# Attention with relative positions: one head's rounding moved behind the next step, and the last pair's weights loaded first

**Profiler page.** How to read it: one execution, slowest core, us unless ns; L and a number is a source line. 1 busy time by engine, 2 the same in 40 slices (tenths; PEclk the granted TensorE clock), 3 DMA queues, 4 the chain that set the end, 5 groups by cost and what they waited for, 6 DMA issues and landing times.

```text
span 3978.9 us, 48167 instructions
## 1 busy us (share of the span) xinstructions
PE 3855.5 (97%) x17552; PEld 2554.3 (64%) x17552; DVE 2007.5 (50%) x2704; ACT 1849.8 (46%) x1908; POOL 1619.6 (41%) x675
## 2 busy tenths in 40 slices
PE   6999999999995999999999999999999999989999
PEld 5888889889884455555555555555555555548887
DVE  5222222222213666666666666666666666654332
ACT  3211211211213666666666666666666666641111
POOL 1000000000000676677777777667777777750000
PEclk9999999999996999999999999999999999999999
DMA  5333333333236778877777777887877777735554
GB/s 206 106 137 139 109 136 134 115 130 136 101 115 155 150 176 175 172 176 176 172 175 172 171 170 174 175 173 170 177 178 170 174 171 173 168 109 189 192 190 158
DMA packets 522534, 631.46 MB, mean 159 GB/s; under 512 B 291772, under 2 KB 344380, under 8 KB 516600
## 3 DMA queue, kind: packets, MB, share of 16 engines
q1 hardware_dynamic: 500928, 603.39, 59.3%
q10 hardware_dynamic: 21432, 25.81, 2.7%
HBM read 362.48 MB, written 277.59 MB: 161 GB/s over the span
## 4 chain that ended last, share of the span: by engine, by line
PE 49%; ACT 9%; DMA 5%; issue 4%; DVE 1%; ACTq 0%; SPq 0%; POOL 0%; DVEq 0%; POOLq 0%
PE ps_s L1056 13%; PE ps_o L1070 10%; PE ps_y L1211 10%; PE aux L1018 10%; DMA den_d<-den 4%; ACT prob L791 4%; ACT shared L734 3%; PE ps_s L1038 3%; ACT offs L707 1%; PE aux L1089 1%; PE aux L999 1%; PE aux L1000 1%; DMA q_pair<-q_lo_d 0%; ACT den L749 0%; DMA offs<-proj_w_t 0%
## 5 line engine op out<-in xcount | busy, mean ns | idle before, releaser
L689 POOL TENSOR_TENSOR prob_sum<-prob_sum,prob 128x1024 f32<-128x1024 f32 x570 | 1379.9, 2446 | 242.0 <-ACT prob L791 241.9
L873 DVE TENSOR_REDUCE half_max<-aux 128x1 f32<-128x512 f32 x1504 | 1037.6, 691 | 526.6 <-PE aux L1018 523.1
L791 ACT ACTIVATE prob<-ps_s 128x1024 f32<-128x1024 f32 x768 | 777.1, 1025 | 681.4 <-PE ps_s L1056 647.2
L1070 PE MATMUL ps_o<-prob,v 128*64 128x512 f32 x3072 | 743.6, 605 | 0.0
L1018 PE MATMUL aux<-shared 128*128 128x512 f32 x1504 | 653.7, 435 | 2.0 <-DVE half_max L873 1.9
L1018 PEld LDWEIGHTS aux<-shared 128*128 128x128 f32 x1504 | 281.0, 187 | 332.8 <-issue 246.6
L1056 PE MATMUL ps_s<-q_pair,k_crossed 128*128 128x512 f32 x1536 | 492.4, 402 | 0.0
L670 POOL MEMSET offs<- 128x128 f32 x1 | 0.2, 205 | 1197.0 <-POOLq L67 1197.0
L1056 PE MATMUL ps_s<-q_biased,k_biased 128*128 128x512 f32 x1536 | 481.0, 394 | 0.0
L347 PE MATMUL ps_qkv<-x_hi,w_hi 128*128 128x512 f32 x1152 | 449.8, 390 | 9.6 <-issue 9.2
L347 PE MATMUL ps_qkv<-x_hi,w_lo 128*128 128x512 f32 x1152 | 449.0, 390 | 0.0
(11 more groups left out here) (85 smaller groups left out, 4086.2 us busy)
## 6 DMA issues: line engine op xcount, KB each, us to landing
q_hi_d<-out_slots SPq DMA_DIRECT2D x96, 256.0 KB, 2.1
q_lo_d<-out_slots SPq DMA_DIRECT2D x96, 256.0 KB, 2.3
k_hi_d<-out_slots SPq DMA_DIRECT2D x96, 256.0 KB, 2.1
k_lo_d<-out_slots SPq DMA_DIRECT2D x96, 256.0 KB, 2.3
v_d<-out_slots SPq DMA_DIRECT2D x128, 192.0 KB, 2.1
q_pair<-q_hi_d SPq DMA_DIRECT2D x48, 512.0 KB, 5.0
q_pair<-q_lo_d SPq DMA_DIRECT2D x48, 512.0 KB, 6.7
shared<-q_hi_d SPq DMA_DIRECT2D x48, 512.0 KB, 14.3
```

The source lines that it names most:

```text
L689: nc.gpsimd.tensor_tensor(prob_sum[:, e, :], prob_sum[:, e, :], prob[:, e, kb % SLOTS, :], ALU.add).then_inc(sums[e], 1)
L791: nc.scalar.activation(prob[:, e, kb % SLOTS, :], ps_s[:, e, :], ACT.Exp).then_inc(exp_done, 1)
L873: nc.vector.reduce_max(half_max[:, t:t + 1], aux[:, BANK[t] * HALF:(BANK[t] + 1) * HALF], AX_X).then_inc(max_done, 1)
L1070: mm = nc.tensor.matmul(ps_o[own[e], cols], v[s][:, kb, own[e]], prob[:, e, kb % SLOTS, cols], start=(kb == 0), stop=(kb == KB - 1))
```

**Starting point.**

- median of 3 runs: 3984.16 us (3983.45 to 3984.23)
- the profiled execution: time, span: 3980.85 us, 3978.9 us
- TensorE (matmul) busy: 3855.5 us, 97%
- VectorE busy: 2007.5 us, 50%
- ScalarE busy: 1849.8 us, 46%
- GpSimd busy: 1619.6 us, 41%
- rounding of w's high rows on ScalarE: 96 instructions, median 2034 ns
- granted TensorE clock, mean: 0.99

**Task.**

```python
# x: (8, 32, 32, 768); 12 heads of 64; H = W = 32, L = 1024
h = group_norm(x, groups=32)
qkv = h.reshape(8, L, 768) @ qkv_w.T + qkv_b          # then q, k, v: (8, 12, L, 64)
rel_h_attn = einsum('bnhwc,hkc->bnhwk', q5, rel_h)    # q5: q as (8, 12, 32, 32, 64)
rel_w_attn = einsum('bnhwc,wkc->bnhwk', q5, rel_w)
bias = (rel_h_attn[..., :, None] + rel_w_attn[..., None, :]).reshape(8, 12, L, L)
scores = einsum('bnqd,bnkd->bnqk', q, k) * 64 ** -0.5 + bias
out = einsum('bnqk,bnkd->bnqd', softmax(scores), v)   # then back to (8, L, 768)
return x + (out @ proj_w.T + proj_b)
```

**Patch.**

- `w_high(n + 2)`, which rounds w's high rows of both heads behind step 6, is called for head 0 behind step 6 and for head 1 behind step 7. TensorE's first tile of a head waits for that head's rounding alone.
- In the last pair, five of the six weight blocks are loaded ahead of the biases, the attention output and the residual (before: four, behind them). The fifth buffer is v's. The sixth block is loaded once the first is split (before: the fifth and sixth, behind the first and second).
- The splits of the last pair get a table: the weights in steps 2 to 5, and the attention output in steps 4 to 7 (before: one of each in every step, ScalarE from step 1, VectorE from step 2). On ScalarE they come behind the request for the denominators.
- The order of matmuls within a step is written as one table with places between halves of scores; places, banks and their order come out as before.

```diff
-        TILE_AT = (((0, 0), (1, 1), (2, 0), (3, 1), (4, 0), (5, 1)),
-                   ((0, 0), (1, 1), (3, 1)),
-                   ((1, 1), (3, 1), (5, 1)),
-                   ((1, 1), (3, 1), (5, 1)),
-                   ((0, 0), (1, 1), (2, 0), (3, 1), (4, 0), (5, 1)),
-                   ((0, 0), (1, 1), (2, 0), (3, 1), (4, 0), (5, 1)),
-                   ((0, 0), (1, 1), (2, 0), (3, 1), (4, 0)),
-                   ())
-        OFFS_AT = ((1, 2), (2, 0), (2, 4), (3, 3))
-        PER_STEP = [len(at) for at in TILE_AT]
+
+        FILL = (((0, 't0'), (2, 't1'), (4, 't0'), (6, 't1'), (8, 't0'), (9, 't1')),
+                ((0, 't0'), (2, 't1'), (4, 'c0'), (6, 't1')),
+                ((0, 'c1'), (2, 't1'), (6, 't1'), (8, 'c2'), (9, 't1')),
+                ((2, 't1'), (6, 't1'), (6, 'c3'), (9, 't1')),
+                ((0, 't0'), (2, 't1'), (4, 't0'), (6, 't1'), (8, 't0'), (9, 't1')),
+                ((0, 't0'), (2, 't1'), (4, 't0'), (6, 't1'), (8, 't0'), (9, 't1')),
+                ((0, 't0'), (2, 't1'), (4, 't0'), (6, 't1'), (8, 't0')), ())
+        PER_STEP = [sum(what[0] == "t" for _, what in fill) for fill in FILL]
         FIRST_TILE = [sum(PER_STEP[:kb]) for kb in range(KB + 1)]
-        BANK = [bank for at in TILE_AT for _, bank in at]
+        BANK = [int(what[1]) for fill in FILL for _, what in fill if what[0] == "t"]
+
+        WP_AT = ((), (), (0, 1), (2, 3), (4,), (5,), (), ())
+        FIRST_AT = ((), (), (), (), (0, 1), (2,), (3, 4), (5,))
+        BEHIND_DEN = 9
+
+        BEHIND_OFFS = {15: 3}
+        BEFORE_OFFS = {0: 6, 1: None, 2: None, 3: None}
...
-        wp_slots = [offs[:, 0, 0:C], offs[:, 1, 0:C], offs_low[:, 0, 0:C], offs_low[:, 1, 0:C]]
+        wp_slots = [offs[:, 0, 0:C], offs[:, 1, 0:C], offs_low[:, 0, 0:C], offs_low[:, 1, 0:C],
+                    v[0][:, :, :].rearrange("p k d -> p (k d)")[:, 0:C]]
...
                 if more:
                     store_h(n + 2, s, 0)
+                if n == NIT - 1:
+                    sp.wait_ge(pv_done, KB * n)
+                    for k in range(5):
+                        load_wp(k)
+                    sp.wait_ge(o_stored, 16 * (NIT - 3))
+                    out_first.load(sp)
+                if more:
                     shift_h(n + 2, s, 0)
...
                 if n == NIT - 1:
-                    sp.wait_ge(o_stored, 16 * (NIT - 3))
-                    sp.wait_ge(pv_done, KB * n)
-                    out_first.load(sp)
-                    for k in range(4):
-                        load_wp(k)
-                    for k in range(4, CB):
-                        sp.wait_ge(wp_lo_done, k - 3)
-                        load_wp(k)
+                    sp.wait_ge(wp_lo_done, 1)
+                    load_wp(5)
                 if before(n, NIT - 1):
...
-            def w_high(n, s):
+            def w_high(n, s, heads=(0, 1)):
 
                 act.wait_ge(w_in, 32 * n + 16)
                 if positive(n - 1):
                     act.wait_ge(tile_done, TILES * (n - 1))
-                for e in range(2):
+                for e in heads:
                     nc.scalar.activation(by_row(q_max[s][w_rows, e, :]), w_raw[:, e], ACT.Identity).then_inc(w_hi_done, 1)
...
                     if kb == 2 and more:
                         copy_offs(n + 2, 2)
-                    if n == NIT - 1 and 0 < kb < KB - 1:
-                        copy_wp(kb - 1)
-                        out_first.split_hi(act, kb - 1)
                     if kb == 2 and positive(n):
                         load_denominators(n - 1)
                     if kb == 5 and before(n, NIT - 1):
                         copy_q(n + 1, 1 - s, (i + 1) % 3)
                     if kb == 6 and more:
-                        w_high(n + 2, s)
+                        w_high(n + 2, s, (0,))
+                    if kb == 7 and more:
+                        w_high(n + 2, s, (1,))
+                    if n == NIT - 1:
+                        for k in WP_AT[kb]:
+                            copy_wp(k)
+                        for k in FIRST_AT[kb]:
+                            out_first.split_hi(act, k)
...
                     if last and kb > 0:
                         last_sum(kb)
-                        if kb > 1:
-                            split_wp(kb - 2)
-                            out_first.split_lo(dve, kb - 2)
+                        for k in WP_AT[kb]:
+                            split_wp(k)
+                        for k in FIRST_AT[kb]:
+                            out_first.split_lo(dve, k)
...
                 if t == 0:
                     pe.wait_ge(max_in, MAX_IN * (n + 1))
-                    pe.wait_ge(w_hi_done, 2 * (n + 1))
+                if t % (2 * KB) == 0:
+                    pe.wait_ge(w_hi_done, 2 * n + e + 1)
+                if t == 0:
                     pe.wait_ge(max_t_done, n)
...
-                if t == FIRST_TILE[2] and positive(n - 1):
+                if t == BEHIND_DEN and positive(n - 1):
                     pe.wait_ge(den_out, n - 1)
-                if t == FIRST_TILE[4] and before(n, NIT - 1):
-                    pe.wait_ge(offs_out, 8 * (n + 2))
-                    pe.wait_ge(h_lo_out, 4 * (n + 2))
+                if t in BEHIND_OFFS and before(n, NIT - 1):
+                    pe.wait_ge(offs_out, 8 * (n + 1) + 2 * BEHIND_OFFS[t] + 2)
+                    pe.wait_ge(h_lo_out, 4 * (n + 1) + BEHIND_OFFS[t] + 1)
```

More of the change, by code:

```diff
@@ L454, in attend @@
             sem(n) for n in ("tile_done", "max_done", "max_ready", "max_t_ps", "max_t_done"))
-        wp_in = [sem(f"wp_in{i}") for i in range(4)]
+        wp_in = [sem(f"wp_in{i}") for i in range(5)]
         wp_hi_done, wp_lo_done = sem("wp_hi_done"), sem("wp_lo_done")
@@ L583, in load_wp @@
             def load_wp(k):
-                sp.dma_start(wp_slots[k % 4], proj_w_t[k * P:(k + 1) * P, :]).then_inc(wp_in[k % 4], 16)
+                sp.dma_start(wp_slots[k % 5], proj_w_t[k * P:(k + 1) * P, :]).then_inc(wp_in[k % 5], 16)
             sp.wait_ge(memsets, 1)
@@ L741, in copy_wp @@
                     act.wait_ge(w_lo_done, 4 * NIT)
-                act.wait_ge(wp_in[k % 4], 16 * (k // 4 + 1))
-                nc.scalar.activation(wp_hi[:, k, :], wp_slots[k % 4], ACT.Identity).then_inc(wp_hi_done, 1)
+                act.wait_ge(wp_in[k % 5], 16 * (k // 5 + 1))
+                nc.scalar.activation(wp_hi[:, k, :], wp_slots[k % 5], ACT.Identity).then_inc(wp_hi_done, 1)
             def copy_denominators(n):
@@ L799, in pair @@
                     exp(n, kb, 0)
-                    if kb in (1, 3) and more:
-                        copy_offs(n + 2, 0 if kb == 1 else 3)
+                    if kb == 1 and more:
+                        copy_offs(n + 2, 0)
+                    if kb == 3 and more:
+                        copy_offs(n + 2, 3)
                     if kb == 5 and positive(n):
@@ L864, in split_wp @@
                 dve.wait_ge(wp_hi_done, k + 1)
-                nc.vector.tensor_tensor(wp_lo[:, k, :], wp_slots[k % 4], words(wp_hi[:, k, :]),
+                nc.vector.tensor_tensor(wp_lo[:, k, :], wp_slots[k % 5], words(wp_hi[:, k, :]),
                                         ALU.subtract).then_inc(wp_lo_done, 1)
@@ L921, in pair, with tiles, low, offs_rest @@
                 last = isinstance(n, int) and n == NIT - 1
-                def tiles(first, end):
+                t = 0
+                def tiles(count):
+                    nonlocal t
                     if before(n, NIT - 1):
-                        for t in range(first, end):
+                        for _ in range(count):
                             row_max(n + 1, t)
+                            t += 1
+                def low(e, half):
+                    if before(n, NIT - 1):
+                        w_low(n + 1, 1 - i % 2, e, half)
+                def offs_rest(c):
+                    if more:
+                        h_low(n + 2, c)
                 for kb in range(KB):
-                    first, end = FIRST_TILE[kb], FIRST_TILE[kb + 1]
-                    low = lambda e, half: w_low(n + 1, 1 - i % 2, e, half) if before(n, NIT - 1) else None
                     if kb == 0:
-                        tiles(first, first + 5)
+                        tiles(5)
                         low(0, 0)
-                        tiles(first + 5, end)
+                        tiles(1)
                     elif kb == 1:
[L936 to L939, removed]
+                        tiles(2)
+                        offs_rest(0)
+                        tiles(1)
                         low(0, 1)
@@ L942, in pair @@
                     elif kb == 2:
[L943 to L946, removed]
+                        tiles(1)
+                        offs_rest(1)
+                        tiles(1)
                         low(1, 1)
-                        tiles(first + 2, end)
-                        if more:
-                            h_low(n + 2, 2)
+                        tiles(1)
```

(51 more changed lines are left out.)

**Estimate beforehand.** The prediction took TensorE, nearly always busy through the 48 pairs, to set the end. From 3984 us it subtracted 23 us for the common pairs and 9 us for the last pair: 3952 us, range 3940 to 3969.

**Effect.** The kernel now needs 0.63% less time.

| | before | after |
|---|---|---|
| median of 4 runs each | 3983.8 us | 3958.94 us (3955.86 to 3960.18) |
| ratio, 95% interval | | 0.9937 (0.992 to 0.9954) |
| the profiled execution: time, span | 3980.85 us, 3978.9 us | 3960.18 us, 3958.4 us |
| first exponential of the first pair, from the span's start | 1298.9 us | 1299.4 us |
| 46 pairs that round ahead, first exponential to first exponential | 2184.2 us | 2168.2 us |

The kernel is 24.9 us faster, 0.63%. The lower five lines are differences between start times in the two timelines. In the profiled execution the 46 pairs give 16.0 us, 0.35 us each, and the last pair 6.6 us; 2.2 us come back elsewhere.

A forecast was written before the change was run, and what follows sets the result against it.

The forecast's parts named there:

- a forecast of 0.50 us: End of a common pair: with one head's rounding behind step 6, TensorE's idle wait for step 7's second exponential goes, 0.50 us.
- the rounding behind step 7 would give nothing back: Behind step 7: the other 2.0 us rounding ends near 2437.2, before the next exponential due near 2438.1, so no loss.
- 0.50 x 46 = 23 us: Common pairs: the 0.50 us saved in each of the 46 pairs that round ahead, 23 us in all.
- The last pair was forecast at 9 us: Last pair: weights loaded first take away most of about 10 us of TensorE idle time; counted as 9 us.
- The wait for the first weight: Last pair: TensorE's 6.90 us idle for the weight queued behind two large loads should mostly go with weights first.
- the wait for the denominators: Last pair: the wait for stored denominators, now before the weights' copies in a shorter step, may keep 2 us.
- the other 3.23 us: Last pair: TensorE's idle time behind VectorE's last low part, 3.23 us, counted in the about 10 us mostly to go.
- The strongest way to the other side: Rounding behind step 7, or loads, delay next exponentials 1.1 us: net loss 0.6 us per pair, 4003 us; slower 0.04.

**Why the prediction was right, and where its terms were off.**

**The main cause.** ScalarE rounded two heads' rows, 4.0 us, in front of step 7's exponentials, and TensorE, which could not begin the next pair before they were done, idled about 0.5 us in every pair. With one head's rounding put behind step 7, where ScalarE had 2.28 us to spare, that wait is gone. It was shown both ways. The split alone, on the old kernel, gave 19.6 us (3961.92 us against 3981.53 us); the new kernel with the two roundings put together again kept 7.3 us only (3974.19 us). The median pair went from 47.38 us to 46.95 us with the change, and to 46.83 us where a second wait was taken away too. That is 0.55 us at most, against a forecast of 0.50 us.

**The forecast said that the rounding behind step 7 would give nothing back. That step failed.** In the trace 0.50 x 46 = 23 us were expected of the pairs and 16.0 us came. Two things took the rest.

*The store of the denominators.* ScalarE's queue waits for it to land before it goes on to step 3's first exponential. From the request of the store to the next request it took 7.24 us before and 7.51 us after (medians). Up to about 7.4 us it costs nothing, as TensorE's own order sets step 3's second exponential 7.28 us behind step 2's; above that it comes out as time. Step 3 was over 0.15 us late in 11 of 43 pairs before and in 17 after; the mean rose from 7.38 to 7.47 us, 0.08 x 46 = 3.8 us. In the new kernel with the roundings put together again, whose pairs are as long as the old ones, the mean was 7.33 us, so this term can be 2 us larger. With the waiting request one step later the time fell to 3946.95 us (3981.53 us for the old kernel beside it), the mean to 7.28 us, and the 46 pairs by 13.1 us. Of what that gained at this step, 0.185 x 46 = 8.5 us, over half had been lost in the old kernel too. The forecast had looked at the pair's end only and had taken the other waits of a pair as fixed.
*VectorE's product of the attention output with the reciprocals.* It takes 1.2 us by itself and waits for a transfer. In the changed kernel step 7's exponentials, and with them GpSimd's sum, come earlier, and the product can fall in behind that sum. This view is the timeline of the changed kernel in such a pair:

```profile
2661.99 5.69 POOL L697 TENSOR_TENSOR prob_sum<-prob_sum,prob 128x1024 f32<-128x1024 f32 x2 [0.61 <-ACT prob L799]
...
2662.30 3.14 DVE L912 TENSOR_TENSOR o<-raw,rec 128x1024 f32<-128x1024 f32 x1 [2.69 <-DMA rec<-rec_d]
...
2665.36 3.35 DVE L887 TENSOR_REDUCE half_max<-aux 128x1 f32<-128x512 f32 x5
...
2666.09 0.50 PE L1044 MATMUL aux<-shared 128*128 128x512 f32 x1 [0.45 <-DVE half_max L887]
...
2667.78 1.02 ACT L799 ACTIVATE prob<-ps_s 128x1024 f32<-128x1024 f32 x1 [1.07 <-PE ps_s L1081]
```

VectorE's product, started 0.31 us behind GpSimd's sum, takes 3.14 us, and the two sums together take 5.69 us instead of 4.7 us. VectorE then reaches the first tile's maximum late, at 2665.36; TensorE's third tile waits 0.45 us for it, and the second exponential comes 2.10 us behind the first at 2665.68 instead of 1.39 us. This happened in six pairs, each 0.70 us longer, 4.2 us; in the old kernel the product never took more than 2.41 us, and in none of its pairs was the place longer. The split alone had two such pairs, again with 0.7 us each, and the run with the later request had none. In the changed kernel and with the split alone, exactly the eight products that began more than 1.1 us behind step 7's first exponential were caught; in the other runs none began so late (the last pair left aside). No run moved the product by itself, so this cause is read from coinciding rows and not shown by an experiment.

The Trainium skill's page "SBUF — State Buffer", section "Who interferes with whom", says that a VectorE instruction with two SBUF inputs contends with a GpSimd instruction that reads SBUF, and that the order of issue decides which of the two is blocked. The trace agrees: behind the sum the product took 3.14 us, and ahead of it (in another pair of the changed kernel, at 2379.41 against 2379.85) 1.23 us, while the two sums took 5.38 us.

Of the 46 pairs' balance, 0.54 x 46 = 24.8 us gained by the medians of steps 6 and 7, less 3.8 us and five products of 0.70 us (the sixth fell into the pair behind them, which is 0.66 us longer), 1.5 us stay unassigned.

**The last pair was forecast at 9 us and measured 7.3 us alone; in the trace it is 6.6 us.** The wait for the first weight went as forecast, from 6.90 to 1.05 us, and what was left of it was indeed the wait for the denominators. The step that failed is the other 3.23 us, TensorE's wait for VectorE at the end, which was to go with the weights and instead grew to 4.44 us. It was never a matter of the weights' arrival: VectorE is behind with its sums, splits and low parts, stretched by GpSimd's sums. One sum took 3.40 us, 1.2 us by itself, while GpSimd's of 2.88 us ran. With the denominators asked for later, TensorE's stall was down to 0.29 us and this wait was 4.69 us. A third term, not in the forecast, helped: after its long idle time TensorE ran at half the clock through one step. The stretches in the old kernel (us; busy time and instructions of TensorE's matmuls, its weight loads, VectorE, ScalarE and GpSimd; granted TensorE clock, DMA share, GB/s):

```profile
3547.00:3549.00 2.00, 1.88 (x7) 1.25 (x8) 1.90 (x1) 1.42 (x3) 1.59 (x1) 0.50 0.04 8
...
3552.00:3556.00 4.00, 4.00 (x22) 1.98 (x20) 3.27 (x4) 2.94 (x4) 1.44 (x1) 1.00 0.19 70
3575.80:3581.00 5.20, 5.11 (x16) 4.15 (x17) 0.97 (x1) 1.02 (x1) 0.00 (x0) 0.70 0.63 184
```

The same view of the changed kernel, one such step and the start of the output projection:

```profile
3531.00:3535.00 4.00, 4.00 (x20) 1.91 (x16) 4.00 (x3) 3.75 (x5) 2.72 (x2) 1.00 0.35 124
...
3554.30:3559.50 5.20, 5.11 (x12) 4.08 (x13) 0.97 (x1) 1.02 (x1) 0.00 (x0) 0.50 0.64 188
```

Behind the idle 6.90 us the granted clock was 0.50, that is 1.2 GHz, and the eight score matmuls and four local ones took 4.5 us instead of 2.5 us. In the changed kernel that step has 1.00. The bill of the last pair is then 5.85 us of waiting and 2.0 us of clock gained, 1.21 us lost, 6.6 us. But behind the 4.44 us the output projection starts at 0.50 where the old kernel had 0.70 in its first 5.2 us, and the stretch to the end is 1.0 us longer.

**The strongest way to the other side** was that the rounding behind step 7 makes the next pair late, and 4003 us. It did not come about. In the pair at 2380 us of the changed kernel that rounding was over at 2382.75, and the next pair's first exponential, at 2383.54, had stood 0.80 us waiting for its scores. Nor did TensorE wait for it, since the first tile of a head now waits for that head alone. With the first tile waiting for both heads, the tile came about 0.9 us later and the kernel took 3989.68 us, slower than the old one. So the finer wait is no ornament: the split needs it.

All in all, 32 us were forecast and 24.9 us measured: the mechanism and its size in one pair were right, and the sum was too large by what later waits in the pair took back.

**What to carry to other kernels.**

When two copies stand in front of an exponential that the busiest engine needs, look for the place with idle time at least as long as one of them, and look at who waits for the copies as one: here the split was worth 19.6 us with a wait for each head, and with one for both the kernel was 8 us slower than before. Before the gain of one place is multiplied by the number of rounds, list the waits of the whole round that have less than 0.5 us to spare: a queue that waits for a transfer, and two engines whose instructions slow each other down, took about 7 of 25 us back. A request for which an in-order queue would have to wait, and that need not be made yet, belongs behind the urgent work: put one step later, it took ScalarE's waits for the store from 57.5 us to none.

**What the runs showed of the hardware that was not expected.**

- The landing of the denominators' store goes with the pair's length: in three runs with a median pair of 47.4 to 47.7 us the median time from its request to the next was 7.17 to 7.24 us, and exponentials waited for it 6 to 12 times, 14 to 29 us in all; in the two with a median pair near 46.95 us it was 7.51 to 7.52 us, and they waited 23 times, 56 to 58 us. Why a denser schedule makes it slower, no run shows.
- A VectorE product of 1.23 us takes up to 3.44 us when it begins behind a GpSimd sum that is still running.
- TensorE's granted clock was 0.50 behind 6.90 us and behind 4.44 us of waiting, and 0.70 on the mean of the first 5.2 us behind 3.23 us; behind 1.05 us of waiting, in the changed kernel's last pair, it was 1.00.
